# Attention and feed-forward layer on eight cores: first K and Q weights loaded ahead of x, the first tiles summed chunk by chunk, projections and batch 1's work in a new order, no GpSimd fills of the lent rows

**Trace summary.** The page is one execution under the profiler, slowest core; times in us unless marked ns, Lnnn a source line. Parts: engine busy times, 40 slices in busy tenths (PEclk is TensorE's granted clock), DMA queues, the critical chain, the costliest instruction groups (busy, mean ns, idle before and its releaser), DMA issues.

```text
span 262.3 us, 3670 instructions; the slowest of 8 cores (260.8 to 262.3 us)
## 1 busy us (share of the span) xinstructions
PE 243.9 (93%) x1283; PEld 182.5 (70%) x1283; DVE 193.2 (74%) x409; ACT 120.0 (46%) x231; POOL 84.1 (32%) x100
## 2 busy tenths in 40 slices
PE   5597999999999999999879999999999999999990
PEld 5474774555666546556534678899999888899990
DVE  4839787967779778998989399977437678537555
ACT  4252475745575365745777855533001144331111
POOL 8601119410100104145654095005753330057000
PEclk9999999999999999999999999999999999999997
DMA  5999401600322302621030532520400004000100
GB/s 147 257 239 270 105 10 27 143 0 19 99 47 69 124 0 73 157 70 60 2 119 9 176 94 91 130 78 0 147 36 30 30 34 150 0 0 2 60 30 30
DMA packets 14246, 20.76 MB, mean 79 GB/s; under 512 B 1442, under 2 KB 10148, under 8 KB 14228
## 3 DMA queue, kind: packets, MB, share of 16 engines
q1 hardware_dynamic: 13600, 18.36, 24.5%
q0 software_dynamic: 624, 2.17, 3.3%
q10 hardware_dynamic: 4, 0.00, 0.0%
HBM read 17.38 MB, written 1.57 MB: 72 GB/s over the span
## 4 chain that ended last, share of the span: by engine, by line
PE 80%; DVE 13%; ACT 3%; issue 2%; DMA 1%; ACTq 0%; DVEq 0%
PE fill_ps L926 25%; PE score_ps L926 13%; PE fill_ps L1081 12%; PE score_ps L1015 11%; PE ctx_ps L1029 8%; PE ctx_ps L1081 7%; DVE score_ps L785 3%; DVE probs L795 2%; PE fill_ps L985 1%; DVE alpha_b L725 1%; PE fill_ps L978 1%; DMA ctx_raw<-in_L_gnn_bq_dram 1%; DVE actl L830 1%; DVE wkl L734 1%; DVE bias_b L725 1%
## 5 line engine op out<-in xcount | busy, mean ns | idle before, releaser
L785 DVE CUSTOM_DVE_ANT_0 score_ps<-score_ps,adj_q 128x512 f32<-128x512 f32 x64 | 42.9, 711 | 18.3 <-PE score_ps L1015 18.3
L653 ACT ACTIVATE probs<-probs 128x512 f32<-128x512 f32 x64 | 38.3, 628 | 34.6 <-DVE probs L795 34.4
L795 DVE TENSOR_TENSOR probs<-score_ps,adj_k 128x512 f32<-128x512 f32 x64 | 41.0, 681 | 1.8 <-PE score_ps L1015 1.8
L474 POOL TENSOR_TENSOR values<-values,gamma_b 128x384 f32<-128x384 f32 x8 | 8.2, 1019 | 75.4 <-ACT values L620 65.1
L1029 PE MATMUL ctx_ps<-probs,values 128*64 128x512 f32 x128 | 31.1, 606 | 0.0
L1015 PE MATMUL score_ps<-q_parts,k_parts 49*128 49x512 f32 x192 | 28.5, 401 | 2.4 <-ACT q_parts L631 1.0
L1015 PEld LDWEIGHTS score_ps<-q_parts,k_parts 49*128 49x128 f32 x192 | 16.8, 185 | 8.8 <-DVE probs L795 4.6
L1081 PE MATMUL fill_ps<-w2h,acth 128*128 128x384 f32 x60 | 20.1, 335 | 0.0
L1081 PE MATMUL fill_ps<-w2h,actl 128*128 128x384 f32 x60 | 20.1, 334 | 0.0
L1081 PE MATMUL fill_ps<-w2l,acth 128*128 128x384 f32 x60 | 20.0, 334 | 0.0
L830 DVE TENSOR_TENSOR actl<-act_f,acth 128x512 fp32r<-128x512 f32 x24 | 18.8, 785 | 0.8
(11 more groups left out here) (168 smaller groups left out, 545.5 us busy)
## 6 DMA issues: line engine op xcount, KB each, us to landing
raw_ff<-in_L_gnn_w_dram SPq DMA_DIRECT2D x12, 384.0 KB, 3.2
adj_q<-in_adj_dram SPq DMA_DIRECT2D x8, 256.0 KB, 6.0
adj_k<-in_adjT_dram SPq DMA_DIRECT2D x8, 256.0 KB, 8.1
x_in<-in_xT_dram SPq DMA_DIRECT2D x6, 256.0 KB, 7.5
x_res<-in_x_dram POOLq DMA_DIRECT2D x2, 768.0 KB, 7.4
x_res<-in_x_dram SPq DMA_DIRECT2D x2, 768.0 KB, 4.8
out_dram<-h_rows SPq DMA_DIRECT2D x8, 192.0 KB, 1.9
k_parts<-k_parts SPq DMA_DIRECT2D x10, 60.0 KB
```

Of the source, the lines that this page charges most:

```text
L653: act.activation(probs[:, slot, h, :], probs[:, slot, h, :], ACT.Exp).then_inc(exp_done, 1)
L785: dve.tensor_tensor_reduce(out=score_ps[u % 2][h][:], in0=score_ps[u % 2][h][:], in1=adj_q[:, i, :], scale=-1.0, scalar=BIG, op0=ALU.add, ...
L795: dve.tensor_tensor(probs[:, x_no % PROB_SLOTS, h, :], score_ps[u % 2][h][:], adj_k[:, i, :], ALU.add)\
```

**Old kernel.**

- median time of the kernel before: 264.55 us
- the profiled execution's own time: 264.12 us
- its span on the slowest core (all cores): 262.3 us (260.8 to 262.3)
- TensorE (PE) busy: 243.9 us, 93%
- VectorE (DVE) busy: 193.2 us, 74%
- ScalarE (ACT) busy: 120.0 us, 46%
- GpSimd (POOL) busy: 84.1 us, 32%
- chain that ended last: PE 80%, DVE 13%, ACT 3%, issue 2%, DMA 1%

**Task.**

```python
# x (16, 512, 384), adj (16, 512, 512), float32; d = 384, 8 heads of dh = 48, D_FF = 1536
def rmsnorm(x, alpha, gamma):
    return alpha * (x * rsqrt(mean(x * x, -1) + 1e-6)) + gamma

def layer(x, attn_bias):
    q, k, v = [split_heads(x @ w + b) for w, b in ((wq, bq), (wk, bk), (wv, bv))]
    scores = einsum('bhqd,bhkd->bhqk', q, k) * dh ** -0.5 + attn_bias[:, None]
    ctx = einsum('bhij,bhjd->bhid', softmax(scores), v)      # heads joined again
    x1 = rmsnorm(x + ctx @ wo + bo, alpha1, gamma1)
    return rmsnorm(x1 + silu(x1 @ w1 + b1) @ w2 + b2, alpha2, gamma2)

out = layernorm(x + layer(x, adj))
```

**Patch.** The loads of Q's first weights go ahead of x, those of the later K and Q weights ahead of V's. In the first K tile and the first Q tile of batch 0 the nine matmuls are summed chunk of x by chunk of x, and the two tiles alternate over steps -9, -8 and -7; all other K and Q tiles add the terms of x's low part before those of the weights' low part. The later K and Q tiles of batch 0 stand in steps -6 to -3, V from -2. The weight splits on ScalarE and VectorE are moved to match, and Q's first ones stand ahead of x's. The GpSimd fills of the constant rows are gone: three small DMAs copy those rows from tile 0 of K once it is complete. Batch 1's K, Q, V and the transposes S and G are given other steps, batch 1's x is split one step earlier, and Wo two steps later.

```diff
--- before.py
+++ after.py
@@ -81,15 +81,15 @@
 
 
 
-FIRST = -7
-SPREAD = {("K", 0, 0): (-7, -7, -7), ("Q", 0, 0): (-6, -6, -6), ("V", 0, 0): (-6, -6, -5), ("K", 1, 0): (-4, -4, -4),
-          ("Q", 1, 0): (-3, -3, -3), ("V", 1, 0): (-2, -2, -2), ("C", 0, 0): (-1,), ("V", 2, 0): (-1, -1, -1),
-          ("K", 2, 0): (0, 0, 0), ("V", 3, 0): (1, 1, 1), ("Q", 2, 0): (1, 1, 1), ("C", 1, 0): (3,), ("S", 0, 0): (3,),
-          ("N", 0, 0): (5,), ("V", 0, 1): (5, 5, 5), ("K", 0, 1): (5, 5, 5), ("C", 2, 0): (7,), ("Q", 0, 1): (7, 7, 7),
-          ("K", 1, 1): (7, 9, 9), ("N", 1, 0): (9,), ("V", 1, 1): (9, 9, 9), ("C", 3, 0): (11,), ("G", 0, 0): (11,),
-          ("Q", 1, 1): (11, 11, 11), ("N", 2, 0): (13,), ("V", 2, 1): (13, 13, 13), ("K", 2, 1): (13, 15, 15), ("C", 0, 1): (15,),
-          ("G", 1, 0): (15,), ("Q", 2, 1): (15, 17, 17), ("N", 3, 0): (17,), ("V", 3, 1): (17, 17, 17), ("C", 1, 1): (19,),
-          ("S", 0, 1): (19,), ("G", 2, 0): (19,),
+FIRST = -9
+SPREAD = {("K", 0, 0): (-9, -8, -7), ("Q", 0, 0): (-9, -8, -7), ("K", 1, 0): (-6, -6, -6), ("K", 2, 0): (-5, -5, -5),
+          ("Q", 1, 0): (-4, -4, -4), ("Q", 2, 0): (-3, -3, -3), ("V", 0, 0): (-2, -2, -2), ("C", 0, 0): (-1,),
+          ("V", 1, 0): (-1, -1, -1), ("V", 2, 0): (0, 0, 0), ("V", 3, 0): (1, 1, 1), ("C", 1, 0): (3,), ("S", 0, 0): (3,),
+          ("V", 0, 1): (3, 3, 3), ("N", 0, 0): (5,), ("K", 0, 1): (5, 5, 5), ("Q", 0, 1): (5, 7, 7), ("C", 2, 0): (7,),
+          ("V", 1, 1): (7, 7, 7), ("N", 1, 0): (9,), ("K", 1, 1): (9, 9, 9), ("V", 2, 1): (9, 11, 11), ("C", 3, 0): (11,),
+          ("Q", 1, 1): (11, 11, 11), ("N", 2, 0): (13,), ("G", 0, 0): (13,), ("K", 2, 1): (13, 13, 13), ("C", 0, 1): (15,),
+          ("G", 1, 0): (15,), ("V", 3, 1): (15, 15, 15), ("N", 3, 0): (17,), ("Q", 2, 1): (17, 17, 17), ("S", 0, 1): (17,),
+          ("C", 1, 1): (19,), ("G", 2, 0): (19,),
           ("N", 0, 1): (21,), ("W", 0, 0): (21, 21, 21), ("C", 2, 1): (23,), ("W", 1, 0): (23, 23, 23), ("W", 2, 0): (23, 23, 23),
           ("N", 1, 1): (25,), ("W", 3, 0): (25, 25, 25), ("C", 3, 1): (27,), ("G", 0, 1): (27,), ("N", 2, 1): (29,),
           ("T", 0, 0): (29,), ("T", 1, 0): (29,), ("T", 2, 0): (31,), ("G", 1, 1): (31,), ("N", 3, 1): (33,), ("G", 2, 1): (35,)}
@@ -113,7 +113,7 @@
 
 FF_FIRST = LAST_STEP
 LAST = FF_FIRST + FC
-X_SPLIT = {(1, 0): 1, (1, 1): 2, (1, 2): 3}
+X_SPLIT = {(1, 0): 0, (1, 1): 1, (1, 2): 2}
 PROB_SLOTS = 3
 
 GAMMA_BY_POOL = ((0, 0), (0, 1), (0, 2))
@@ -129,7 +129,7 @@
 
 W_SPLIT = {s: i for i, s in enumerate([22, 24, 25, 28, FF_FIRST, FF_FIRST + 1] + [FF_FIRST + f for f in (2, 3, 5, 6, 8, 9)])}
 LOAD_AHEAD = 2
-WO_HI, WO_LO = 0, 1
+WO_HI, WO_LO = 2, 3
 
 
 CHUNK_PAIR = [((c + 1) * P - 1) // (2 * DH) for c in range(DC)]
@@ -201,7 +201,7 @@
         weights_hi, weights_lo = [[sem(f"{n}{i}") for i in range(6)] for n in ("weights_hi", "weights_lo")]
         bq_scaled, bias_rows_ready = sem("bq_scaled"), sem("bias_rows_ready")
         bias_turned, bias_ready = sem("bias_turned"), sem("bias_ready")
-        lent_zeroed, moved = sem("lent_zeroed"), [sem(f"moved{b}") for b in range(B)]
+        moved = [sem(f"moved{b}") for b in range(B)]
         slots_copied, slots_turned, slots_hi, slots_lo = sem("slots_copied"), sem("slots_turned"), sem("slots_hi"), sem("slots_lo")
         x_loaded = [[sem(f"x_loaded{b}_{c}") for c in range(DC)] for b in range(B)]
         x_res_loaded = sem("x_res_loaded")
@@ -282,7 +282,7 @@
         def w_lo_count(i):
             return sum(len(chunks(raw)) for raw, _, _ in SPLITS[i][1])
 
-        HI_SPLITS, LO_SPLITS = {-7: (WV,), -6: (3, 4), WO_HI: (WO,)}, {-6: (WV,), -5: (3,), -4: (4,)}
+        HI_SPLITS, LO_SPLITS = {-8: (3,), -7: (4,), -4: (WV,), WO_HI: (WO,)}, {-8: (3,), -6: (4,), -3: (WV,)}
         NEEDS = {("K", 0): 0, ("Q", 0): 1, ("V", 0): WV, ("K", 1): 3, ("Q", 1): 4, ("W", 0): WO}
         FIRST_OF = [next(work for work in FILLS if work[0] in "KV" and work[2] == b) for b in range(B)]
 
@@ -308,10 +308,16 @@
         MOVES = {i: [(to, n, HALF * h + DH + 1 + sum(m for _, m in runs[:k]))
                      for h in range(2) for runs in [lent_runs(SLOTS + SPARE * (2 * i + h), SPARE)] for k, (to, n) in enumerate(runs)]
                  for i in range(TILES)}
-        ALL_MOVED = 16 * 2 * (1 + sum(len(MOVES[i]) for i in range(TILES)))
+        ALL_MOVED = 16 * 2 * (1 + sum(len(MOVES[i]) for i in range(TILES))) + 16 * 3
 
         def move_lent(eng, b, kind, i):
             whole = q_parts if kind == "Q" else k_parts
+            if kind == "K" and i == 0:
+
+                slots = [part[0:HALF + 1:HALF].bitcast(F32) for part in (k_parts, q_parts)]
+                eng.dma_start(slots[0][:, :, TILES + b, :], slots[0][:, :, 0, :]).then_inc(moved[b], 16)
+                for part in range(2):
+                    eng.dma_start(slots[1][:, part, TILES + b, :], slots[0][:, 1, 0, :]).then_inc(moved[b], 16)
             for to, n, of in MOVES[i]:
                 eng.dma_start(whole[to:to + n, :, TILES + b, :].bitcast(F32), whole[of:of + n, :, i, :].bitcast(F32)).then_inc(moved[b], 16)
 
@@ -386,13 +392,13 @@
                 sp.dma_start(raw_ff[:, i % RAW, :].rearrange(how, **sizes), src).then_inc(raw_loaded[i % RAW], 16)
 
             load_weight(0)
+            load_weight(1)
             load_x(0)
-            load_weight(1)
+            load_weight(3)
+            load_adj_q(0, 0)
+            load_weight(4)
+            load_adj_q(0, 1)
             load_weight(WV)
-            load_adj_q(0, 0)
-            load_weight(3)
-            load_adj_q(0, 1)
-            load_weight(4)
             for i in range(2, QT):
                 load_adj_q(0, i)
             sp.dma_start(gamma_b[:], bv.rearrange("(o n) -> o n", o=1).broadcast_to([P, D])).then_inc(bv_loaded, 16)
@@ -460,13 +466,6 @@
             pool.wait_ge(zeroed, 5)
             pool.affine_select(out=ident[:], in_=ident[:], compare_op=ALU.not_equal, fill=1.0, base=0,
                                pattern=[[-1, P]], channel_multiplier=1).then_inc(ident_ready, 1)
-            pool.wait_ge(ident_ready, 1)
-            for h in range(2):
-                slot = slice(HALF * h, HALF * h + 1)
-                pool.memset(q_parts[slot, :, TILES:, :].bitcast(F32), 0.0).then_inc(lent_zeroed, 1)
-                pool.memset(k_parts[slot, 0, TILES:, :].bitcast(F32), 1.0).then_inc(lent_zeroed, 1)
-                pool.memset(k_parts[slot, 1, TILES:, :].bitcast(F32), 0.0).then_inc(lent_zeroed, 1)
-            pool.wait_ge(lent_zeroed, 6)
             pool.memset(values[:, :, :, :, DH:], 1.0).then_inc(ones_ready, 1)
 
             def bias_values(b, i):
@@ -592,13 +591,12 @@
             for q, bias in enumerate((bk, bq)):
                 act.dma_start(ctx_raw[0:1, q, 0:D], bias.rearrange("(o n) -> o n", o=1)).then_inc(qk_bias_loaded, 16)
             split_hi(0)
-            split_x(0, 0)
+            split_hi(1)
             act.wait_ge(bias_turned, 1)
             act.activation(qk_bias[:, 0:2 * TILES], ctx_ps[:, 0:2 * TILES], ACT.Copy).then_inc(bias_ready, 1)
             act.activation(qk_bias[0:2 * SLOTS, 2 * TILES:], ctx_ps[0:2 * SLOTS, 2 * TILES:2 * TILES + 1], ACT.Copy).then_inc(bias_ready, 1)
-            for c in range(1, DC):
+            for c in range(DC):
                 split_x(0, c)
-            split_hi(1)
             act.wait_ge(bias_ready, 2)
 
             def read_banks(s, kinds):
@@ -765,10 +763,10 @@
                                   ALU.mult).then_inc(normed, 1)
 
             split_lo(0)
+            split_lo(1)
             for c in range(DC):
                 dve.wait_ge(xT_hi, c + 1)
                 dve.tensor_tensor(xTl[:, c, :], x_in[:, c, :], xTh[:, c, :].bitcast(F32), ALU.subtract).then_inc(xT_lo, 1)
-            split_lo(1)
             dve.wait_ge(bias_ready, 2)
 
             def step(s):
@@ -959,8 +957,10 @@
                     wh, wl = (wqh, wql) if kind == "Q" else (wkh, wkl)
                     by_w_lo = [(w_lo_there, [(wl[:, c, cols], hi[:, c, :]) for c in range(DC)])]
                     by_x_lo = [(x_lo[c], [(wh[:, c, cols], lo[:, c, :])]) for c in range(DC)]
-                    product_by_part(bank[:], [[(x_hi[c], [(wh[:, c, cols], hi[:, c, :])]) for c in range(DC)],
-                                              *((by_x_lo, by_w_lo) if i else (by_w_lo, by_x_lo))], parts, qk_done)
+                    by_chunk = [[(x_hi[c], [(wh[:, c, cols], hi[:, c, :])]), (w_lo_there, [(wl[:, c, cols], hi[:, c, :])]),
+                                 by_x_lo[c]] for c in range(DC)]
+                    product_by_part(bank[:], by_chunk if (i, b) == (0, 0) else [
+                        [(x_hi[c], [(wh[:, c, cols], hi[:, c, :])]) for c in range(DC)], by_x_lo, by_w_lo], parts, qk_done)
                 elif kind == "V":
                     product_by_part(bank[:, 0:D + 2 * SLOTS], [[(x_hi[c], [(hi[:, c, cols], wvh[:, c, :])]) for c in range(DC)],
```

(1 more changed line is left out.)

**After the run.** The edit saved 0.52% of the run time.

The changed kernel takes 263.1 us (median), against 264.5 us before; the ratio is 0.9948, 95% interval 0.9931 to 0.9966. It is faster by 0.5%; 261.3 us was predicted, and 263.1 lies in the stated range. The gain is less than half of what was forecast.

The account below looks back on a forecast made before the run. The prediction took TensorE to bound the kernel, busy 243.9 of 262.3 us. Its sum was 264.55 - 3.7 (start) + 0.5, with zero for batch 1's new order, giving 261.3 us, range 259.0 to 263.8.

Parts of the forecast that it names:

- the zero for batch 1's new order: Batch 1's reordered steps: neither add nor remove TensorE work, counted as zero, with an uncertainty of about 1 us.
- the 3.7 that were forecast: Start of the kernel: first scores near 14.5 us instead of 18.18, a gain of 3.7 us.
- The fills slow VectorE: Start: GpSimd's fills slow VectorE's bias copies (3.77 us); without them the bias is in place near 5 us, not 9.
- What TensorE loses at the start reaches the end almost whole: Whole kernel: TensorE, busy 243.9 of 262.3 us, has only small gaps after 15 us, so start losses persist.
- The first scores come near 14.5 us: Start: x at some 8 us, K and Q done at 11 to 12, later weights hold the next tile; 3.7 us gained.
- The load order and the summation by chunk bring the first scores forward: Start: with wk, wq and x (1.16 MB) ahead, K and Q, summed by chunk, end at 11 to 12 us.
- The prediction's case for a slower kernel: Batch 1: waits on ScalarE and VectorE grow by 5 us, start gives only 3.7, time 265.9 us; slower 0.07.
- VectorE, full from 20 to 25 us, may give back half a us: VectorE at 20 to 25 us: may give back half a us once its work comes earlier; called a small term.

**Why the prediction was wrong in its size.**

The main cause of the measured outcome: taking GpSimd's six fills away gains 3.1 us, and the rest of the change gives about half of that back, by two gaps of 0.64 us that batch 1's new order makes on TensorE near 104 us, behind which some cores run at half clock for about 3.4 us. The kernel before without the fills, and nothing else, took 261.48 us; the whole change took 263.1; the whole change with the one entry that makes the gaps put back took 260.43; the whole change with the fills back took 266.04, against 264.5 before. The step of the prediction that failed is the zero for batch 1's new order, which cost 1.9 us; the gain of the start came out 0.6 us below the 3.7 that were forecast, on average over the cores. Together, 264.5 less 3.1 for the start plus 1.9 for batch 1 is 263.3 us, near the 263.1 measured.

- **The fills slow VectorE; without them the bias will be in place near 5 us instead of 9.** Right. The bias was turned at 4.9 us. A copy of 90 to 192 elements took 0.9 to 1.9 us while the fills ran (these took 1.0 to 1.8 us each) and 0.2 us without them, though the two engines wrote different tensors. The Trainium skill's page "SBUF — State Buffer", section "SBUF: two separate sides", says that VectorE in its two-port modes and GpSimd share a pair of ports as an exclusive lock, held for a whole instruction, so that the loser blocks fully. The traces agree in the times: on all eight cores of the kernel before, and again with the fills put back into the changed kernel, each of the seven copies ended 0.06 to 0.16 us after the end of a fill. In which mode the copies ran is not shown.

- **What TensorE loses at the start reaches the end almost whole.** Right on each core, to 0.1 us where the clock stayed up: in the changed kernel five cores that got to the first scores at 13.8 to 16.8 us all took 242.3 to 242.4 us from there to the end. But the time is the slowest core's, and the prediction never asked how the cores differ.

- **The first scores come near 14.5 us, a gain of 3.7 us; x is there at some 8 us, the first K and Q tiles end at 11 to 12 us, and then the later weights hold TensorE.** Too large a term, and with another limit. They came at 15.9 us on average and at 13.8 to 17.8 us on single cores (17.6 to 18.7 before). With the 1.0 us of work that the changed kernel has done more by then, the start gained 3.1 us on average, and the core that profiled slowest gained 1.4. The last part of x was split at 8.7 to 9.9 us, but the first K and Q tiles ended at 11.5 to 15.8 us, because most of their 18 matmuls ran at the lower clock; behind them TensorE waited for no weights on any core. Two things make the spread. x lands behind Q's weights, and ScalarE could split its first chunk from 6.1 us on one core and from 7.9 us on another. And after an idle stretch of 1.2 to 3.3 us the first matmuls of 512 columns ran 0.43 us apart instead of 0.23, until somewhere between 10 and 14.5 us; on the core with the shortest idle stretch hardly any did. With dummy matmuls in that stretch the same work went from 9.1 us (on the slowest core) to 6.5 us, and the kernel took 261.65 us. The length of the idle stretch does not set the number of slow matmuls by itself, though: the core that was idle for 3.3 us had 13 of them, cores with 1.5 to 1.8 us had 6 to 14, and with x loaded ahead of Q's weights a core that was never idle for over 0.1 us between 1.4 and 10.7 us had nine. The Trainium skill's page "TensorE: Matmul & The Clock Gate", section "What's actually happening", says that the number of slow matmuls at the start differs between runs of one kernel; here it differs between the cores of one run, from about one to 14 of 18.

- **The load order and the summation by chunk bring the first scores forward.** They gave nothing on average. Without them, with the fills gone alone, the first scores came at 15.0 us with 1.0 us less work done, which is the same start. Its range over the cores was 1.2 us; the changed start had 4.0 us in the changed kernel's profile, but 1.8 and 1.2 us in those of the two kernels that share it and have another order of batch 1, so that it spreads the cores more is not shown. An attempt to put x ahead of Q's weights again in the changed kernel took 264.35 us, but it brought a wait of 1.59 us of its own, so the worth of the load order by itself stays open.

- **The new order of batch 1 neither adds nor removes TensorE work and counts as zero, with an uncertainty of about 1 us.** This is the step that failed. The order moves the transposes of V's extra columns from step 19 to 17, and leaves step 19 so thin that in step 20 TensorE waits twice for VectorE. With that one entry put back the kernel took 260.43 us instead of 263.1; with all of batch 1's old order 261.2. Of the 2.7 us, about 0.9 are the gaps and 1.6 the clock on the cores that lost it. The rest of the new order does no harm and seems to gain: with only that entry put back six of eight cores took 241.4 to 241.6 us from their first scores to the end, with all of the old order 242.4 to 242.7. The prediction's case for a slower kernel did name gaps in batch 1 as the danger, but priced them as waits alone; the clock that a core loses behind them was not in it.

- **VectorE, full from 20 to 25 us, may give back half a us.** No row shows it as a loss of its own. TensorE was busy 8.9 of 10 us between 20 and 30 us on every core of the changed kernel, and 8.5 to 9.4 before.

With the one entry put back, at 260.4 us, the kernel came 0.9 us under the forecast.

How sure the clock is as a cause: eight cores of one profiled execution were read for each kernel. With the two gaps (the changed kernel as it is, with dummies added, with x loaded first, and with the fills back) 9 of 32 cores were granted 0.91 between 100 and 120 us. Without them (the kernel before, the same without the fills, and the changed kernel with either the one entry or all of batch 1's old order put back) none of 32 was. Where it happened, the rest of the kernel took 1.5 us or more longer. That the gaps bring the fall on rests on this count and on the one entry that closed them; what decides which cores fall is not shown.

**What to carry to other kernels.**

When an engine off the critical path has work early on, look at the durations on the engine beside it: copies of 100 elements that take 1 us are waiting for something, and moving the other engine's work away may be worth the whole change. A new order of the same work is not free for adding none: read, step by step, whether each step still has enough matmuls to cover VectorE, since gaps cost their own length and, two close together as here, on some cores a stretch of half clock behind them. With eight cores the slowest counts, so compare all cores at a landmark (first scores, here), not one core, and more than one execution before a spread is put down to the change.

**What the runs showed of the hardware.**

- Behind two gaps of 0.64 us within 1.8 us, with TensorE at the upper clock before, 9 of 32 core traces show the lower clock for about 3.4 us, and none of 32 without the two gaps; the eight matmuls behind them took 3.09 us instead of 1.94. A single gap of 0.85 us, which the kernel before has near 91 us, was followed by it in none of its eight cores.
- The granted clock in the records does not always show the lower level. Core 0 of the kernel before is granted 1.00 between 10 and 15 us:

```profile
10.00:15.00 5.00, 4.90 (x12) 3.46 (x13) 2.19 (x9) 2.23 (x8) 0.91 (x1) 1.00 0.97 278
```

```profile
11.88 1.48 PE L926 MATMUL fill_ps<-xTh,wkl 128*128 128x512 f32 x3
```

  In this stretch three matmuls of 512 columns took 1.48 us in a row, as on the cores that were granted 0.50. At the start the distance between matmuls is the better witness.
- A GpSimd fill of one partition with 1,024 elements took 0.9 to 1.2 us, and with 2,048 elements 1.8 to 1.9 us, as much as the 1.0 us for 1,024 elements in all 128 partitions.
- Not every VectorE instruction waits for a GpSimd fill. In the kernel before a subtraction of 128x512 that started 0.2 us behind the start of a fill of 1.0 us took 0.68 us; in the changed kernel, with no fill beside it, it took 0.69 us.
